# Score sets of attention as two products of 64 columns in place of four of 32: what happens to the time

## The chip, the cores and the metric

The kernel runs on one NeuronCore of a Trainium2 chip. The metric is the device time of one execution in microseconds (us), the median of three runs. In the profile PE is TensorE's products, PEld its weight loads, DVE is VectorE, ACT ScalarE, POOL GpSimd and SP SyncE.

## The reference

A pre-norm transformer layer over x of 8 sequences, 1024 tokens and 256 features, with 16 heads of 16 features, causal attention, and a mixture of 8 experts, one of which is chosen for each token:

```python
q, k, v = (jnp.einsum('bsd,hde->bhse', y, w) for w in (wq, wk, wv))
scores = jnp.einsum('bhse,bhte->bhst', q, k) / math.sqrt(HEAD) + causal
weights = jax.nn.softmax(scores, axis=-1)
attn = jnp.einsum('bhst,bhte->bshe', weights, v).reshape(...)
out = attn @ wo + x
# then a layernorm, a router (softmax over 8, argmax), and the chosen expert's
# W1 (256 x 512), gelu, W2 (512 x 256), scaled with the router's weight
```

## The kernel before

Four stages follow each other, each behind the other's barrier: `projections` (layernorm, q, k and v), `attention`, `routing` (output projection, second norm, router) and `mlp` (the experts). The change lies in `attention` alone.

Attention takes the 128 pairs of a sequence and a head in 32 groups of four heads (GROUPS, GH). q and k are held as bf16 parts, stacked along the partitions, so that one product over 96 rows (KROWS) gives scores of nearly f32 accuracy. Scores are computed twice. First with queries on the partitions, to find each row's maximum: `fill_buffer` (L912 to L940) computes a tile of 128 queries against all keys up to its diagonal into one of two double banks of PSUM, and VectorE (`largest`, L898) adds the causal mask and takes the maximum. A tile of index 4 or more has over 512 keys, and its columns go in two pieces (`t0`): the first 512, and the rest with the diagonal block at its end. The negated maxima are split into bf16 parts by GpSimd, turned by TensorE (`turn_max`, L948), copied by ScalarE and put by a DMA as three more rows under q (MROWS = 99 rows). Then `scores` (L951 to L969) computes the scores again with keys on the partitions, minus the maximum, into one of three PSUM banks (SB), and ScalarE takes the exponential of each (L846). A unit is a block of 128 keys against a half of 512 queries: UNITS lists four units of half 0 and eight of half 1. Where the unit's keys cross the diagonal (`j >= 4 * half`), products start at a later column (`skip`) and GpSimd zeroes the rest of the triangle (L787). `weigh` (L986) multiplies the exponentials with the values, one product of 32 columns a head and four heads side by side.

Everything that TensorE does in attention is 32 columns of the array wide. A 128 x n block of scores is a set of four products, each over a strip of 32 stationary columns (STRIP), which writes its own 32 partitions of PSUM.

The order on all engines is written out in PATTERN, a string with a letter for each item of a group: F is a call of `fill_buffer`, S a call of `scores` (or of `turn_max`), W one of `weigh`. STREAM lists the S items (unit, first head, heads), ITEM_ORDER the F items. All four engines walk through the same PATTERN and meet on semaphores: `filled` (4 for each set that ends a tile's row), `drained` (VectorE), `step_ready` (4 for each score step), `step_taken` (ScalarE).

Outside attention most of TensorE's products take the whole array of 128 rows and 128 columns. The exceptions are a few for the router at the end of `projections`: `turn_router` (L541 with 8 rows and 16 columns, L543 twice with 128 rows and 16 columns) lies between the products L568 and L579, and `fold_router` (L549 four times with 16 rows and 128 columns) follows the last L579.

Of the kernel before, what the change touches and what calls it, by code (L numbers as in the profile page):

```python
# [13 lines left out]
P = 128  # L14
# [26 lines left out]
STRIP = 32  # L41
# [3 lines left out]
MROWS = KROWS + PARTS  # L45
# [14 lines left out]
def wait(eng, sem, value):  # L60

    if isinstance(value, int) and value <= 0:
        return
    eng.wait_ge(sem, value)
# [539 lines left out]
STACKS = 3  # L604
SB = 3
STRIPS = P // STRIP
MASKED_FROM = 0
FEEDS, RESIDUALS = 6, 4
EAGER, INVERT_LAST = 4, 2
# [22 lines left out]

HEADS_OF = [ITEMS[k][2] if ITEMS[k][0] >= MASKED_FROM else 1 for k in ITEM_ORDER]


def parts_upto(fill):

    return fill // NI * sum(HEADS_OF) + sum(HEADS_OF[:fill % NI])
# [23 lines left out]
def attention(nc, psum, c, stacks, vrows, feed, tail, experts, resident, experts_in):  # L662


    qparts, kparts, qst, kst, stack_in = stacks
    with ExitStack() as ctx:
# [3 lines left out]
        def sem(name):  # L670
            return ctx.enter_context(nc.semaphore(name))
# [19 lines left out]
        step_ready, step_taken = sem("step_ready"), sem("step_taken")  # L691
# [5 lines left out]
        def _(sp):  # L697
# [22 lines left out]
            for group in range(GROUPS):  # L720
# [4 lines left out]
                if group + 1 < GROUPS:  # L725
                    wait(sp, pv_done, STRIPS * NU * group)
                    load_v(group + 1)
# [6 lines left out]
                if group == GROUPS - 1:  # L734
                    sp.wait_ge(pv_done, STRIPS * NU * group)
                    sp.wait_ge(tail["rsum_out"], 16 * (PAIRS - 1))
# [12 lines left out]
        def _(pool):  # L749
# [12 lines left out]
            def place(group):  # L762

                wait(pool, pv_done, STRIPS * NU * (group - 1))
                wait(pool, v_in[group % 2], 16 * (group // 2 + 1))
# [50 lines left out]
        def _(act):  # L816
            def evacuate(group, half):

                wait(act, pv_done, STRIPS * (NU * group + (4, NU)[half]))
                wait(act, oT_out[half], 16 * group)  # L820
# [9 lines left out]
            def turned_max(group, half):  # L830

                number = NUMBER[group, "m%d" % half]
                wait(act, step_ready, STRIPS * (number + 1))
                wait(act, m_in[half], 16 * group)
# [3 lines left out]
            def exponential(group, entry):  # L838
# [3 lines left out]
                if h0 == 0:  # L842

                    wait(act, pv_done, STRIPS * (NU * group + n - 2))
                wait(act, step_ready, STRIPS * (number + 1))
# [34 lines left out]
        def _(dve):  # L880
            def largest(fill):
# [6 lines left out]
                dst = mneg[:, group % 2, tile // CT].rearrange("p (h t) -> p h t", t=CT)[:, h0:h0 + n, tile % CT]  # L888
                if tile < MASKED_FROM:
                    wait(dve, filled, STRIPS * parts_upto(fill + 1))  # L890
# [19 lines left out]
        @block.tensor  # L910
        def _(pe):
            def fill_buffer(fill):  # L912

                group, k, buf = fill // NI, ITEM_ORDER[fill % NI], fill % 2
                tile, h0, n = ITEMS[k]
                slot = group % STACKS
                if fill % NI == 0:
                    wait(pe, stack_in[slot], 192 * (group // STACKS + 1))
                wait(pe, drained, parts_upto(fill - 1) if fill else 0)
                cols = (tile + 1) * P  # L920
                dst = psum[:, 2 * buf:2 * buf + 2].rearrange("p b n -> p (b n)")
                for a in range(n):
                    h = h0 + a
                    at0 = a * cols if tile < 2 else a * 512
                    q = qst[0:KROWS, slot, tile // CT, h, (tile % CT) * P:(tile % CT + 1) * P]
                    for t0 in range(0, cols, 512):
                        t1 = min(cols, t0 + 512)
                        for c0 in range(0, P, STRIP):
                            end = t1 if t1 < cols or tile < MASKED_FROM else cols - P + c0 + STRIP
                            mm = pe.matmul(dst[c0:c0 + STRIP, at0 + t0:at0 + end], q[:, c0:c0 + STRIP],  # L930
                                           kst[0:KROWS, slot, h, t0:end], start=True,
                                           stop=(t1 < cols or tile >= MASKED_FROM), skip_group_check=True)
                            if t1 == cols and tile >= MASKED_FROM:
                                mm.then_inc(filled, 1)
                    if tile < MASKED_FROM:
                        for c0 in range(0, P, STRIP):
                            mm = pe.matmul(dst[c0:c0 + STRIP, at0 + cols - P:at0 + cols], identb[:, c0:c0 + STRIP],
                                           mask[:, :], start=False, stop=True, skip_group_check=True)
                            if a == n - 1:
                                mm.then_inc(filled, 1)  # L940

            def turn_max(group, half):
                number = NUMBER[group, "m%d" % half]
                wait(pe, m_split, 2 * group + half + 1)
                wait(pe, step_taken, number + 1 - SB)
                flat = mparts[:, half].rearrange("p a m -> p (a m)")
                for c0 in range(0, 4 * GH * CT, STRIP):
                    pe.matmul(psum[c0:c0 + STRIP, 4 + number % SB, 0:P], flat[:, c0:c0 + STRIP], identb[:, :],  # L948
                              start=True, stop=True).then_inc(step_ready, STRIPS * STRIP // (4 * GH * CT))

            def scores(group, entry):  # L951
                n, h0, nh = entry
                number = NUMBER[group, entry]
                slot = group % STACKS
                half, j = UNITS[n]
                cols = columns(half, j)
                if j == 0 and h0 == 0:
                    wait(pe, m_in[half], 16 * (group + 1))

                wait(pe, step_taken, number + 1 - SB)  # L960
                for a in range(nh):
                    for c0 in range(0, P, STRIP):
                        skip = c0 if j >= 4 * half else 0
                        mm = pe.matmul(psum[c0:c0 + STRIP, 4 + number % SB, a * cols + skip:(a + 1) * cols],  # L964
                                       kst[0:MROWS, slot, h0 + a, j * P + c0:j * P + c0 + STRIP],
                                       qst[0:MROWS, slot, half, h0 + a, CH - cols + skip:CH],
                                       start=True, stop=True)
                        if a == nh - 1:
                            mm.then_inc(step_ready, 1)  # L969

            def weigh(unit):

                group, n = unit // NU, unit % NU
                half, j = UNITS[n]
                cols = columns(half, j)
                if n == 0:
                    wait(pe, v_placed, group + 1)
                if j == 0:

                    wait(pe, oT_ready, 2 * group + half)  # L980
                if j >= 4 * half:
                    wait(pe, masked, 8 * group + j + 1)
                else:
                    wait(pe, step_taken, NUMBER[group, LAST_STEP[n]] + 1)
                for h in range(GH):
                    pe.matmul(psum[32 * h:32 * h + 32, 7, CH - cols:CH], vst[:, group % 2, j, h * VW:(h + 1) * VW],  # L986
                              pT[:, n % 3, h, 0:cols], start=(j == 0), stop=(j == 4 * half + 3),
                              skip_group_check=True).then_inc(pv_done, 1)

            pe.wait_ge(pad_set, 1)  # L990
            for fill in range(LEAD):
                fill_buffer(fill)
                if fill == EARLY:
                    for half in range(2):
                        if OWNER["m%d" % half]:
                            turn_max(0, half)
            fill, unit = LEAD, -LAG
            for group in range(GROUPS):
                steps = iter(STREAM)
                for kind in PATTERN:  # L1000
                    if kind == "S":
                        entry = next(steps)
                        if entry not in OWNER:
                            scores(group, entry)
                        elif whose(entry, group) < GROUPS:
                            turn_max(whose(entry, group), int(entry[1]))
                    elif kind == "F":
                        if fill < NI * GROUPS:
                            fill_buffer(fill)
                        fill += 1  # L1010
                    else:
                        if unit >= 0:
                            weigh(unit)
                        unit += 1
            for unit in range(NU * GROUPS - LAG, NU * GROUPS):
                weigh(unit)
# [583 lines left out]
```

## Time and profile before

| | |
|---|---|
| median of 3 runs | 1531.29 us (1528.29 to 1537.97) |
| the profiled execution | 1539.82 us, span 1538.1 us |
| mean granted clock of TensorE over the span | 0.948 |
| TensorE busy (products) | 1382.8 us, 90% |
| VectorE busy | 1151.7 us, 75% |
| ScalarE busy | 951.1 us, 62% |
| GpSimd busy | 455.0 us, 30% |

The profile is of one execution; its times don't add up to the median of the runs, but stand within 0.6% of it. A product's record reaches beyond the time in which its columns enter the array, since its end is modelled, so records of products that follow each other overlap, and a group's busy time is the union of its records. An operation's mean duration is of single records.

### The profile page before, as it was taken

The page shows a single profiled execution, that of the slowest core. Times are in us where ns is not written, and L with a number is a line of the kernel's source. Part 1 is how long each engine was busy: PE and PEld are TensorE (multiplying, and loading weights), DVE is VectorE, ACT ScalarE, POOL GpSimd, SP SyncE. Part 2 cuts the span into 40 slices and gives each one's busy share as a digit, 9 for nine tenths or more (in the row PEclk, how much of TensorE's full clock was granted, in tenths as well). Part 3 has the DMA queues.
Part 4 walks back from the last instruction along what each step waited for, and adds up shares of the span by engine and source line. Part 5 has one row for each costly group of instructions (what it writes and reads, how often), then busy time and mean ns, then how long its engine had stood idle before and what let it go on. Part 6 is the DMA issues. An engine that isn't in the chain of part 4 may idle for free. (4 is left out here: it accounts for less than half of the span.)

```text
span 1538.1 us, 47978 instructions
## 1 busy us (share of the span) xinstructions
PE 1382.8 (90%) x18823; PEld 921.5 (60%) x18823; DVE 1151.7 (75%) x3248; ACT 951.1 (62%) x1884; POOL 455.0 (30%) x837
## 2 busy tenths in 40 slices
PE   5999949898999999999999999995888749999997
PEld 2665523455555555555555555552777649999996
DVE  5888839897989898988899988980788735555553
ACT  3777534787878787878788887884111125555553
POOL 3222401222222223232323222331255522222222
PEclk9999976999999999999999999997888759999999
DMA  6999696796757575857576666626576132222220
GB/s 160 281 278 293 187 217 99 160 184 133 108 87 114 81 119 82 121 88 106 91 104 101 93 105 89 106 48 202 161 244 205 57 101 68 67 75 69 69 70 25
DMA packets 212864, 194.18 MB, mean 126 GB/s; under 512 B 72861, under 2 KB 177694, under 8 KB 212512
## 3 DMA queue, kind: packets, MB, share of 16 engines
q1 hardware_dynamic: 181968, 163.66, 52.4%
q0 software_dynamic: 6528, 16.92, 3.0%
q10 hardware_dynamic: 24144, 10.52, 2.7%
q8 instruction: 151, 2.47, 0.8%
q14 instruction: 73, 0.60, 0.2%
HBM read 112.90 MB, written 78.40 MB: 124 GB/s over the span
## 5 line engine op out<-in xcount | busy, mean ns | idle before, releaser
L898 DVE CUSTOM_DVE_ANT_0 masked_row<-psum,causal 128x640 bf16<-128x640 f32 (+7 forms) x1024 | 713.4, 753 | 104.3 <-PE psum L930 95.8
L846 ACT ACTIVATE pT<-psum 128x512 f32<-128x512 f32 (+2 forms) x1248 | 619.4, 580 | 153.1 <-PE psum L964 139.4
L964 PE MATMUL psum<-qst,kst 99*32 99x512 bf16 (+15 forms) x6144 | 441.4, 316 | 16.3 <-issue 11.7
L930 PE MATMUL psum<-kst,qst 96*32 96x512 bf16 (+13 forms) x6144 | 399.2, 320 | 36.0 <-POOL mparts L754 18.2
L986 PE MATMUL psum<-pT,vst 128*32 128x512 f32 (+3 forms) x3072 | 340.6, 489 | 2.3 <-issue 1.8
L964 PEld LDWEIGHTS psum<-qst,kst 99*32 99x32 bf16 x6144 | 186.3, 95 | 207.3 <-ACT pT L846 111.0
L787 POOL TENSOR_SCALAR_AFFINE_SELECT pT<-pT 128x512 f32<-128x512 f32 x256 | 160.9, 635 | 404.3 <-ACT pT L846 404.2
L930 PEld LDWEIGHTS psum<-kst,qst 96*32 96x32 bf16 x6144 | 170.0, 97 | 157.7 <-DVE mneg L898 91.7
L1555 PE MATMUL psum<-hT_m,w1t 128*128 128x128 f32 x1152 | 142.6, 278 | 0.0
L1555 PEld LDWEIGHTS psum<-hT_m,w1t 128*128 128x128 f32 x1152 | 136.6, 195 | 0.1
L1568 PE MATMUL psum<-w_sb,gT 128*128 x576 | 136.3, 380 | 0.0
L1439 POOL DMA_INDIRECT out<-orow,token_m x72 | 70.8, 984 | 216.2 <-DVE orow L1484 216.2
L1516 ACT ACTIVATE gT<-pre 128x512 f32<-128x512 f32 x72 | 45.3, 630 | 128.9 <-DVE pre L1467 128.9
L986 PEld LDWEIGHTS psum<-pT,vst 128*32 128x32 f32 x3072 | 110.0, 110 | 20.8 <-ACT oT L821 4.9
L568 PE MATMUL psum<-yT,wqkv 128*128 128x512 f32 x256 | 116.8, 610 | 5.2 <-DVE rest L419 2.8
L1568 PEld LDWEIGHTS psum<-w_sb,gT 128*128 128x128 f32 x576 | 104.0, 191 | 11.4 <-issue 0.3
L1467 DVE TENSOR_TENSOR pre<-psum,b1s 128x512 f32<-128x512 f32 x72 | 49.8, 691 | 57.2 <-PE psum L1555 57.2
L1188 PE MATMUL psum<-wo_sb,aT 128*128 128x256 f32 x256 | 75.9, 463 | 14.6 <-DVE aT L1251 14.6
L568 PEld LDWEIGHTS psum<-yT,wqkv 128*128 128x128 f32 x256 | 50.0, 197 | 62.9 <-issue 56.9
L1478 DVE TENSOR_TENSOR o<-psum,b2s 128x256 f32<-128x256 f32 x72 | 30.6, 424 | 74.3 <-PE psum L1568 74.3
L898 DVE DVE_READ_ACCUMULATOR2_ANT mneg<- 128x1 f32 x1024 | 85.3, 83 | 0.0
L1141 POOL DMA_INDIRECT dealt<-rows,slot x64 | 67.9, 1061 | 56.6 <-DVE slot L1332 41.4
(136 smaller groups left out, 1278.9 us busy)
## 6 DMA issues: line engine op xcount, KB each, us to landing
qst<-qparts SPq DMA_DIRECT2D x192, 128.0 KB, 6.7
kst<-kparts SPq DMA_DIRECT2D x192, 128.0 KB, 7.2
attn_dram<-oT SPq DMA_DIRECT2D x64, 256.0 KB, 5.7
qparts<-parts SPq DMA_DIRECT2D x64, 192.0 KB, 4.3
kparts<-parts SPq DMA_DIRECT2D x32, 384.0 KB, 5.3
rows_m<-dealt SPq DMA_DIRECT2D x72, 130.0 KB, 2.1
xt<-L_attn_x_in SPq DMA_DIRECT2D x16, 512.0 KB, 5.5
xz_dram<-xz SPq DMA_DIRECT2D x16, 512.0 KB, 4.2
```

Source lines behind the costliest of these rows:

```text
L568: last = pe.matmul(psum[:, m], wqkv[:, m // 2, k, (m % 2) * P:(m % 2 + 1) * P], yT[:, u, k], start=(k == 0), stop=(k == DK - 1))
L787: pool.affine_select(out=part, in_=part, compare_op=ALU.is_ge, fill=0.0, base=0, pattern=[[0, GH], [1, P]], channel_multiplier=-1).then_in ...
L846: act.activation(pT[:, n % 3, h0:h0 + nh, 0:cols], psum[:, 4 + number % SB, 0:nh * cols].rearrange("p (h n) -> p h n", h=nh), ACT.Exp, sca ...
L898: dve.tensor_tensor_reduce(masked_row[:, buf, a * cols:(a + 1) * cols], flat[:, at0:at0 + cols], causal[:, S - cols:S], -1.0, 3e38, ALU.ad ...
L930: mm = pe.matmul(dst[c0:c0 + STRIP, at0 + t0:at0 + end], q[:, c0:c0 + STRIP], kst[0:KROWS, slot, h, t0:end], start=True, stop=(t1 < cols o ...
L964: mm = pe.matmul(psum[c0:c0 + STRIP, 4 + number % SB, a * cols + skip:(a + 1) * cols], kst[0:MROWS, slot, h0 + a, j * P + c0:j * P + c0 + ...
L986: pe.matmul(psum[32 * h:32 * h + 32, 7, CH - cols:CH], vst[:, group % 2, j, h * VW:(h + 1) * VW], pT[:, n % 3, h, 0:cols], start=(j == 0), ...
L1141: pool.indirect_dma_start(out=dealt[:, :], out_offset=bass.IndirectOffsetOnAxis(ap=slot[:, n % RU, t:t + 1].bitcast(U32), axis=0), in_=row ...
L1188: mm = pe.matmul(psum[:, 2 * (n % 2) + t // 2, (t % 2) * D:(t % 2 + 1) * D], aT[:, n % 2, k, t * P:(t + 1) * P], c["wo"][:, k], start=(k = ...
L1439: pool.indirect_dma_start(out=out, out_offset=bass.IndirectOffsetOnAxis(ap=token[:, u].bitcast(U32), axis=0), in_=orow[:, u], in_offset=No ...
L1555: mm = pe.matmul(psum[:, 2 + u % 2, f * P:(f + 1) * P], w1t[:, u % 2, k * FF + f * P:k * FF + (f + 1) * P], hT[:, u % 2, k], start=(k == 0 ...
L1568: mm = pe.matmul(psum[:, 4 + u % 2, 0:D], gT[:, u % 2, k], w2[:, bass.ds(e * (FK * D) + k * D, D)], start=(k == 0), stop=(k == FK - 1))
```

## The change

In `fill_buffer` the pieces of 512 columns that don't end at the diagonal (the first piece of tiles 4 to 7), and in `scores` the units whose keys lie wholly below the diagonal (half 1, j from 0 to 3), are issued as two products with 64 stationary columns each (WIDE), which write 64 partitions of PSUM each. All other sets stay at four products of 32 columns. In `scores` each product of the last head then adds `width // STRIP` to `step_ready`, so the sum stays four. The products of values and the turned maxima aren't changed.

```diff
+WIDE = 2 * STRIP
@@ fill_buffer
-                        for c0 in range(0, P, STRIP):
+                        width = STRIP if t1 == cols else WIDE
+                        for c0 in range(0, P, width):
                             end = t1 if t1 < cols or tile < MASKED_FROM else cols - P + c0 + STRIP
-                            mm = pe.matmul(dst[c0:c0 + STRIP, at0 + t0:at0 + end], q[:, c0:c0 + STRIP],
+                            mm = pe.matmul(dst[c0:c0 + width, at0 + t0:at0 + end], q[:, c0:c0 + width],
                                            kst[0:KROWS, slot, h, t0:end], start=True,
@@ scores
-                    for c0 in range(0, P, STRIP):
+                    width = STRIP if j >= 4 * half else WIDE
+                    for c0 in range(0, P, width):
                         skip = c0 if j >= 4 * half else 0
-                        mm = pe.matmul(psum[c0:c0 + STRIP, 4 + number % SB, a * cols + skip:(a + 1) * cols],
-                                       kst[0:MROWS, slot, h0 + a, j * P + c0:j * P + c0 + STRIP],
+                        mm = pe.matmul(psum[c0:c0 + width, 4 + number % SB, a * cols + skip:(a + 1) * cols],
+                                       kst[0:MROWS, slot, h0 + a, j * P + c0:j * P + c0 + width],
                                        qst[0:MROWS, slot, half, h0 + a, CH - cols + skip:CH],
                                        start=True, stop=True)
                         if a == nh - 1:
-                            mm.then_inc(step_ready, 1)
+                            mm.then_inc(step_ready, width // STRIP)
```

## Rows read from the trace of the kernel before

**Rows 1.** The page, part 1: busy us (share of the span) xinstructions.

```profile
PE 1382.8 (90%) x18823; PEld 921.5 (60%) x18823; DVE 1151.7 (75%) x3248; ACT 951.1 (62%) x1884; POOL 455.0 (30%) x837
```

**Rows 2.** Busy time by stretch, 300 to 1050 us (its first row: the columns).

```profile
core 0: us, PE busy (x) PEld busy (x) DVE busy (x) ACT busy (x) POOL busy (x), PEclk, DMA share, GB/s
...
450.00:600.00 150.00, 144.03 (x2908) 81.88 (x2902) 134.82 (x388) 122.14 (x259) 43.19 (x102) 1.00 0.65 98
...
sum 750.00, PE 716.43 PEld 405.89 DVE 655.51 ACT 607.83 POOL 213.23; mean PE 143.29 PEld 81.18 DVE 131.10 ACT 121.57 POOL 42.65
```

**Rows 3.** Single lines L930, L964: durations in ns, first and last start.

```profile
L930 PE MATMUL psum<-kst,qst x6144: 175/337/635, 226.6 to 1032.1; 96*32 96x512 bf16 x73, 96*32 96x32 bf16 x12, 96*32 96x160 bf16 x11, 96*32 96x416 bf16 x10
...
L964 PE MATMUL psum<-qst,kst x6144: 175/338/634, 250.3 to 1055.0; 99*32 99x512 bf16 x73, 99*32 99x352 bf16 x11, 99*32 99x96 bf16 x11, 99*32 99x32 bf16 x11
```

**Rows 4.** The page, costliest groups: | busy us, mean ns | idle before, releaser.

```profile
L898 DVE CUSTOM_DVE_ANT_0 masked_row<-psum,causal 128x640 bf16<-128x640 f32 (+7 forms) x1024 | 713.4, 753 | 104.3 <-PE psum L930 95.8
L846 ACT ACTIVATE pT<-psum 128x512 f32<-128x512 f32 (+2 forms) x1248 | 619.4, 580 | 153.1 <-PE psum L964 139.4
L964 PE MATMUL psum<-qst,kst 99*32 99x512 bf16 (+15 forms) x6144 | 441.4, 316 | 16.3 <-issue 11.7
L930 PE MATMUL psum<-kst,qst 96*32 96x512 bf16 (+13 forms) x6144 | 399.2, 320 | 36.0 <-POOL mparts L754 18.2
L986 PE MATMUL psum<-pT,vst 128*32 128x512 f32 (+3 forms) x3072 | 340.6, 489 | 2.3 <-issue 1.8
```

**Rows 5.** Waits, 300 to 1050 us: total us, times, longest us.

```profile
ACT pT L846 <- PE psum L964: 125.6, 214, 2.7
...
DVE masked_row L898 <- PE psum L930: 72.1, 110, 2.8
```

**Rows 6.** Timeline, 600.1 to 603.3 us: start us, us, engine, line, operation, xcount.

```profile
600.63 0.33 PEld L964 LDWEIGHTS psum<-qst,kst 99*32 99x32 bf16 x8
600.75 0.61 PE L964 MATMUL psum<-qst,kst 99*32 99x512 bf16 x8
...
601.58 0.39 PE L964 MATMUL psum<-qst,kst 99*32 99x512 bf16 x4
```

**Rows 7.** Groups with shapes kept apart: rows*columns of the weights, then operand; | busy us, mean ns.

```profile
L986 PE MATMUL psum<-pT,vst 128*32 128x512 f32 x1536 | 215.7, 596 | 2.0 <-issue 1.8
...
L568 PE MATMUL psum<-yT,wqkv 128*128 128x512 f32 x256 | 116.8, 610 | 5.2 <-DVE rest L419 2.8 <-ACT yT L470 2.3
...
L948 PEld LDWEIGHTS psum<-identb,mparts 128*32 128x32 bf16 x128 | 8.4, 94 | 24.3 <-issue 24.3
...
L1226 PEld LDWEIGHTS psum<-chosen,ones 128*128 128x128 bf16 x96 | 3.6, 97 | 0.0
```

**Rows 8.** Timeline of PE, then of PEld, 203.3 to 204.6 us.

```profile
203.00 1.02 PE L568 MATMUL psum<-yT,wqkv 128*128 128x512 f32 x2
203.95 0.17 PE L541 MATMUL psum<-ident,wgq 8*16 8x8 f32 x1
204.06 0.39 PE L543 MATMUL psum<-ident,wred 128*16 128x128 f32 x2
204.28 0.60 PE L579 MATMUL psum<-wqkv,yT 128*128 128x256 f32 x2
...
203.95 0.08 PEld L541 LDWEIGHTS psum<-ident,wgq 8*16 8x16 f32 x1 [0.76 <-issue]
204.06 0.10 PEld L543 LDWEIGHTS psum<-ident,wred 128*16 128x16 f32 x2
204.17 0.52 PEld L579 LDWEIGHTS psum<-wqkv,yT 128*128 128x128 f32 x3
```

**Rows 9.** Timeline, 207.2 to 208.5 us, and the single line L384.

```profile
206.87 1.03 PE L579 MATMUL psum<-wqkv,yT 128*128 128x256 f32 x4
...
207.83 0.52 PEld L549 LDWEIGHTS psum<-wgT,wredT 16*128 16x128 f32 x4 [0.33 <-issue]
207.83 0.61 PE L549 MATMUL psum<-wgT,wredT 16*128 16x8 f32 x4
...
L384 DVE COPY wredT<-psum x1: 402/402/402, 206.8 to 206.8; 16x256 f32<-16x256 f32 x1
```

## The prediction

> **What bounds the kernel now.** I read the page's busy shares first [rows 1]: TensorE 1382.8 us of 1538.1, VectorE 1151.7, ScalarE 951.1. That is an average over four stages, and the change touches one of them, attention. So I went to the stretches [rows 2]. From 300 to 1050 us TensorE is busy 716.4 of 750 us, VectorE 655.5 and ScalarE 607.8, and in the stretch shown TensorE's granted clock is 1.00, its upper level of 2.4 GHz. Nearly all of attention lies there: its first score product starts at 226.6 us, its last at 1055.0 us [rows 3].
>
> Next the costliest groups, to see what each engine does and what it waits for [rows 4]. VectorE's one operation (L898) waited 95.8 us for TensorE's L930; ScalarE's exponentials (L846) waited 139.4 us for L964. The three TensorE lines together sat idle 36.0 + 16.3 + 2.3 = 54.6 us, of which 18.2 us is one wait, for the pad that GpSimd sets before the first product. That leaves 36 us of idle in 6144 + 6144 + 3072 products. The waits in time tell the same [rows 5]: the two other engines wait for TensorE's results, 125.6 and 72.1 us.
>
> But "busy" is not yet "streaming", as a product's record runs on after its last column has gone in. The timeline shows the real rhythm [rows 6]. Eight products of L964, two sets of four, take 0.61 us together while one lasts 0.38 to 0.39: the second set begins some 0.22 us after the first, which is 512 columns at 2.4 GHz (0.213 us). Hence the four products of a set run side by side, each in its own strip of 32 array columns, and the sets follow each other without a gap. The weight loads of both sets begin at 600.63, before the first product at 600.75: they lie under the products before. So TensorE bounds attention, at the rate at which columns enter the array. VectorE, at 655.5 of 750 us, has some 12% to spare: it follows and doesn't set the pace, so time added between TensorE's sets stretches the stage.
>
> **The change, part by part.** *Which sets.* Per group of four heads there are 48 sets of L930 and 48 of L964. Wide become the first 512 columns of tiles 4 to 7 in L930 (4 tiles x 4 heads = 16) and units 4 to 7 in L964 (16), so 32 x 32 groups = 1024 sets, all of 512 columns. Each loses two loads and two products, 2048 of each.
>
> *What a wide set streams.* Still 512 columns, still side by side, now in two halves. No row shows a 64-column bf16 product. The nearest say that width isn't time [rows 7]: 512 f32 columns took 596 ns at a width of 32 (L986) and 610 at 128 (L568). So 0.213 us stays: a gain of 0. The load of 64 bf16 columns lies between 94 ns (32 columns) and 97 (128) [rows 7], and it is hidden under the set ahead as before. Were it not, 1024 x 0.097 = 99 us.
>
> *What the fewer instructions give.* The 4096 fewer loads and products lie under streaming columns, and the cover is the 0.213 us of the set ahead, so 0. At most they could end the idle put down to issue, 11.7 us at L964 [rows 4] and the little there is of it at L930: some 17 us. Half of the semaphore signals go too (one product adds 2), under the same bound. VectorE, ScalarE and GpSimd keep every instruction; no DMA moves, and no wait is added or moved past another.
>
> *What is added: changes of the array's shape.* This is the one new thing. Today every product of attention is 32 columns wide: L930, L964, L986 and the turned maxima (L948). Afterwards the array alternates between 32 and 64. A wide set of L930 always has its own diagonal set behind it, so each of the 16 ends in a change back. Of the 16 wide sets of L964 in a group, those that PATTERN puts right ahead of a wide L930 set join its run; the others make 4 runs of their own. So 20 runs a group, 40 changes, 1280 in 32 groups, less one as the very first set is wide: 1279.
>
> *What a change of shape costs.* The trace has no change between 32 and 64. It has four changes of another kind, at the router's small products. First [rows 8]: the last two products of L568 take 1.02 us, of which 0.59 is the last one's record, so it starts at 203.43 and streams, at the 0.43 us of its neighbours, until 203.86. The next load (L541, 8 rows and 16 columns, after 128 x 128) starts at 203.95: 0.09 us with nothing entering the array, and no load taken ahead. Then L541 to L543 (8 rows to 128): 8 columns, which are over at once, and the next load at 204.06, 0.10 us later. Third [rows 9]: four products of L579 take 1.03 us with 0.38 for the last, so it starts at 207.52 and streams 0.22 until 207.74. The load of L549 (16 rows) starts at 207.83, again 0.09 late, though its input (wredT) was copied at 206.8 + 0.4 = 207.2. The fourth says the opposite [rows 8]: from L543 (128 x 16) to L579 (128 x 128) the load starts at 204.17, together with L543's second product, and the product at 204.28, as that one's 128 columns are through. Nothing is lost. So three changes cost 0.09 to 0.10 us each and one cost 0.
>
> The three that cost changed the rows, one of them the columns too; the free one changed columns only, from narrow to wide. Ours changes columns only, both ways, with products in flight in the other strips. That is why I keep both ends: 0, and from above a full emptying, the part of the record after the stream (0.38 - 0.213 = 0.17 us) plus an unhidden load (0.097) = 0.26. I take 0.10. It is what three of four changes show, and the free one left a single narrow product for the whole array, where no strip but the first was in use; ours has every strip streaming when the shape changes.
>
> The Trainium skill ("TensorEngine Tiling (Array Packing)", Key Properties) says that a change of tiling mode, not of the tile alone, drains TensorE. It would settle the disagreement of the rows against this change: by it all 1279 changes cost (1641 us), by the free row none (1531 us).
>
> *The sum.* 1279 x 0.10 = 128 us. A change that falls where TensorE waits for another engine anyway costs nothing; of the 36 us of such idle [rows 4] I count half, 18 us, as many sets at which waits stand don't change shape. 128 - 18 = +110 us. The durations are of an execution with a span of 1538.1 us (1539.8 in all), 0.5% over the median of 1531.3; a sum of such small terms carries over, so 1531 + 110 = 1641 us. The wait that ends later is VectorE's for L930 and ScalarE's for L964.
>
> **Rivals.** *A: the change of shape is free* (as from L543 to L579). Then streaming, which bounds, is the same, and the time is 1531, with at most a few us either way. For it: the only row with columns alone. Against: that row is one, from narrow to wide, with one strip in use. *B: it costs in one direction only* (back to narrow, the one not seen as free): 640 x 0.10 = 64, less 12 absorbed, gives 1583. *C: full emptying with an unhidden load,* 0.26 us: 333 - 18 = 315, so 1846. Against it: the gaps of [rows 8, 9] are measured and smaller. *D, faster:* changes are free and TensorE's issue was what cost the idle at L930 and L964; halving the instructions of a third of the sets returns up to 17 us: 1514. It decides only if a change costs under 17 / 1279 = 0.013 us. Against it: loads run ahead of products by more than 0.1 us [rows 6], so issue isn't late there.
>
> **How the numbers follow.** The forecast (0.10 us each, both ways) 0.58; B 0.10; C 0.08; A 0.20; D 0.04. The forecast's own range is 1590 to 1700: below, 0.07 us a change and twice the absorption; above, 0.13 us, as an emptying also waits for the longest of a diagonal set's four strips (they end 32 columns, 13 ns, apart) and the four restart one behind the other. A has too much chance to be left out, so the range is 1526 to 1700; outside are C, D and the tails, some 0.17. A measurement of this kernel tells about 1% (15 us) from no change. Slower by more: 0.58 + 0.10 + 0.08 = 0.76; within: 0.20; faster: 0.04.
>
> **What would show it.** 5120 products in L930 and in L964 each. Right: loads at the changes start about 0.09 us after the last column instead of under it; the last L964 product near 1165 us instead of 1055; VectorE in mid-attention busy some 0.78 to 0.80 of the time instead of 0.90; the waits on L930 and L964 grown; the routing and expert stages as long as before. Wrong: loads that still run under the set ahead at each change, or a wide product that lasts longer than 0.38 us. A gap of another size mis-sizes the term and not the mechanism.

## The result, and the profile after

| | before | after |
|---|---|---|
| median | 1533.26 us (1528.29 to 1537.97, 4 runs) | 1640.28 us (1636.82 to 1641.62, 4 runs) |
| ratio | 1 | 1.0683, 95% interval 1.0634 to 1.0733 |
| span of the profiled execution | 1538.1 us | 1639.9 us |
| TensorE products | 18823 | 16775 |
| first to last score product | 226.6 to 1055.0 us | 225.6 to 1162.6 us |

The median before is of four executions here; the one ahead of the prediction was of three. The change makes the kernel 107 us slower, and all of it lies in attention: from 828 to 937 us between the first and the last score product, 109 us. What comes before and after that stretch took 710 us before and 703 after.

The page of the changed kernel, parts 1 and 5 (the line numbers are 1 to 3 higher than before: L932 was L930, L967 was L964, L989 was L986, L950 was L948, L899 was L898, L847 was L846):

```profile
PE 1508.6 (92%) x16775; PEld 830.9 (51%) x16775; DVE 1163.4 (71%) x3248; ACT 971.1 (59%) x1884; POOL 456.1 (28%) x837
...
L899 DVE CUSTOM_DVE_ANT_0 masked_row<-psum,causal 128x640 bf16<-128x640 f32 (+7 forms) x1024 | 724.4, 754 | 200.8 <-PE psum L932 200.0
L847 ACT ACTIVATE pT<-psum 128x512 f32<-128x512 f32 (+2 forms) x1248 | 637.8, 568 | 229.7 <-PE psum L967 202.7
L932 PE MATMUL psum<-kst,qst 96*64 96x512 bf16 (+15 forms) x5120 | 445.4, 313 | 26.7 <-POOL mparts L755 18.3
L967 PE MATMUL psum<-qst,kst 99*64 99x512 bf16 (+16 forms) x5120 | 409.9, 304 | 4.4 <-ACT pT L847 1.5
L932 PEld LDWEIGHTS psum<-kst,qst 96*32 96x32 bf16 (+1 forms) x5120 | 154.8, 98 | 359.6 <-issue 218.4
```

These answer to [rows 1, 4]. TensorE has 2048 products fewer and is recorded busy for 126 us more. VectorE's and ScalarE's operations are as long as they were (754 and 568 ns, against 753 and 580), and it is their waiting for TensorE that grew: 95.8 to 200.0 us, and 139.4 to 202.7 us. The last line is the new thing. Weight loads of L932 now wait 218.4 us for "issue", that is for nothing which the profile shows. In the kernel before it was 12.1 us:

```profile
L930 PEld LDWEIGHTS psum<-kst,qst 96*32 96x32 bf16 x6144 | 170.0, 97 | 157.7 <-DVE mneg L898 91.7 <-POOL mparts L754 18.3 <-issue 12.1
```

The stretches answer to [rows 2]. VectorE falls from 134.82 to 120.02 busy us of 150, a share of 0.80, and TensorE's granted clock stays at 1.00, so the clock has no part in what this stretch lost:

```profile
450.00:600.00 150.00, 148.49 (x2228) 57.47 (x2230) 120.02 (x336) 109.96 (x225) 38.86 (x93) 1.00 0.56 83
```

A single change of width shows where the time goes. The timeline of the changed kernel, 601.3 to 602.5 us:

```profile
601.39 0.39 PE L967 MATMUL psum<-qst,kst 99*32 99x512 bf16 x4
...
601.95 0.11 PEld L932 LDWEIGHTS psum<-kst,qst 96*64 96x64 bf16 x2 [0.45 <-DVE mneg L899]
601.95 0.68 PE L932 MATMUL psum<-kst,qst 96*64 96x512 bf16 x6 [0.17 <-DVE mneg L899]
...
602.28 0.10 PEld L932 LDWEIGHTS psum<-kst,qst 96*32 96x32 bf16 x4 [0.23 <-issue]
```

The wide set of 512 columns starts at 601.95. Its columns take 0.213 us, so with its own load in the open they are in at about 602.19. The loads of the narrow set behind it wait for no semaphore, yet they start at 602.28, when in [rows 6] loads started 0.12 us ahead of the products they belong to. I read this as the array being emptied, with nothing loaded ahead meanwhile. The change to wide at 601.95 shows no cost of its own, as TensorE waited for VectorE there (`<-DVE mneg`); such places are where a change can be absorbed.

The same can be worked out for all products of attention from their single records: the start of each, less the latest time at which columns of earlier ones were still entering (start plus columns at 2.4 GHz, twice that for a record of f32, as the 0.43 us between products of 512 f32 columns in [rows 8] shows). It gives the time in which the array took in nothing:

```
                           at changes of shape                        elsewhere   all
                           to wide            back to narrow          us          us
before                     -                  -                       92.8        93
changed kernel             639 x, median 96   640 x, median 120 ns    39.6        190
  its changes, us          74.6               76.2
```

So 1279 changes cost 150.8 us, 0.118 us each, and 53 us of idle that was there before is gone. The net is 98 us of the 109.

### The profile page after: what moved, and what is told of

Read it like the earlier page. It is cut to its first block and busy times, and to the rows that moved or that the text cites. A ratio compares the mean times of both kernels' runs of the same rounds, so it can differ in the third digit from the quotient of the medians.

```text
span 1639.9 us, 44362 instructions
## 1 busy us (share of the span) xinstructions
PE 1508.6 (92%) x16775; PEld 830.9 (51%) x16775; DVE 1163.4 (71%) x3248; ACT 971.1 (59%) x1884; POOL 456.1 (28%) x837
## 5 line engine op out<-in xcount | busy, mean ns | idle before, releaser
L899 DVE CUSTOM_DVE_ANT_0 masked_row<-psum,causal 128x640 bf16<-128x640 f32 (+7 forms) x1024 | 724.4, 754 | 200.8 <-PE psum L932 200.0
L847 ACT ACTIVATE pT<-psum 128x512 f32<-128x512 f32 (+2 forms) x1248 | 637.8, 568 | 229.7 <-PE psum L967 202.7
L932 PE MATMUL psum<-kst,qst 96*64 96x512 bf16 (+15 forms) x5120 | 445.4, 313 | 26.7 <-POOL mparts L755 18.3
L967 PE MATMUL psum<-qst,kst 99*64 99x512 bf16 (+16 forms) x5120 | 409.9, 304 | 4.4 <-ACT pT L847 1.5
L932 PEld LDWEIGHTS psum<-kst,qst 96*32 96x32 bf16 (+1 forms) x5120 | 154.8, 98 | 359.6 <-issue 218.4
L989 PE MATMUL psum<-pT,vst 128*32 128x512 f32 (+3 forms) x3072 | 333.7, 490 | 2.5 <-issue 1.9
L967 PEld LDWEIGHTS psum<-qst,kst 99*32 99x32 bf16 (+1 forms) x5120 | 158.8, 98 | 191.2 <-issue 117.3
L989 PEld LDWEIGHTS psum<-pT,vst 128*32 128x32 f32 x3072 | 92.2, 110 | 28.8 <-issue 13.5
L899 DVE DVE_READ_ACCUMULATOR2_ANT mneg<- 128x1 f32 x1024 | 85.1, 83 | 0.0
```

Of the source, the lines that this page charges most:

```text
L847: act.activation(pT[:, n % 3, h0:h0 + nh, 0:cols], psum[:, 4 + number % SB, 0:nh * cols].rearrange("p (h n) -> p h n", h=nh), ACT.Exp, sca ...
L899: dve.tensor_tensor_reduce(masked_row[:, buf, a * cols:(a + 1) * cols], flat[:, at0:at0 + cols], causal[:, S - cols:S], -1.0, 3e38, ALU.ad ...
L932: mm = pe.matmul(dst[c0:c0 + width, at0 + t0:at0 + end], q[:, c0:c0 + width], kst[0:KROWS, slot, h, t0:end], start=True, stop=(t1 < cols o ...
L967: mm = pe.matmul(psum[c0:c0 + width, 4 + number % SB, a * cols + skip:(a + 1) * cols], kst[0:MROWS, slot, h0 + a, j * P + c0:j * P + c0 + ...
```

## The experiments

Theory 1 is the forecast's: the cost lies at each change of the array's shape, whatever the width of the products beside it. Rival 2, which the result left open, is that products of 64 columns cost more in themselves. Every run is compared with the kernel before on the same chip.

**Only the maxima wide, and only the score steps wide.**

```diff
  # maxima only: in scores
-                    width = STRIP if j >= 4 * half else WIDE
+                    width = STRIP
  # score steps only: in fill_buffer
-                        width = STRIP if t1 == cols else WIDE
+                        width = STRIP
```

> Only the sets of the row maxima (tiles 4 to 7, 512 sets) are issued as two products of 64 columns; all score steps stay at four of 32. The order of TensorE's sets then has 1023 changes of width in place of 1279. Theory 1 (each change of width empties the array, a gap of about 0.12 us, of which the idle that was there before takes back a third, so 0.084 us net as in the changed kernel: 107 us over 1279): 1023 x 0.084 = +86 us over the kernel before, and load gaps only at these changes. Rival 2 (the wide product is slow in itself, wherever it stands): half of the 1024 wide sets, so +54 us. Rival 3 (only the change that stands inside a score step matters, by what it does to ScalarE): about 0.

> Only the score steps of units 4 to 7 (512 sets) are issued as two products of 64 columns; the sets of the row maxima stay at four of 32. Wide sets now often follow each other, so there are 628 changes of width. Theory 1 (cost at the changes, 0.084 us net each): +53 us over the kernel before. Rival 2 (cost in the wide sets): half of the wide sets, +54 us, the same as it says for the maxima alone; the two runs together tell them apart, as theory 1 wants a ratio of 1023 to 628 and rival 2 of 1 to 1. Rival 3: the whole +107 us.

Measured: 1610.95 us (1.0518, 1.0465 to 1.0572) and 1588.62 us (1.0382, 1.0322 to 1.0442), against 1531.23: +80 and +57 us for the same number of wide sets. Neither is near 0 or 107 us, so rival 3 is out. The ratio is 1.4, between the 1.6 of theory 1 and the 1.0 of rival 2, and the two intervals allow anything from 1.05 to 1.8, so these runs alone hardly decide it; for each change it is 0.078 and 0.091 us. The idle by single records gives the 23 us between the two runs. The changes cost 126.6 us in 1023 (0.124 each) and 64.0 in 628 (0.102), but with wide maxima the idle elsewhere falls from 92.8 to 31.0 us and with wide score steps only to 70.7. That is a net of 65 and 42 us. Some 15 us of either run lie in no gap.

**All score sets wide.** Diagonal sets and turned maxima too; only the values stay in strips of 32.

```diff
-                        width = STRIP if t1 == cols else WIDE
+                        width = WIDE
-                            end = ... else cols - P + c0 + STRIP
+                            end = ... else cols - P + c0 + width
-                                mm.then_inc(filled, 1)
+                                mm.then_inc(filled, width // STRIP)
  # scores
-                    width = STRIP if j >= 4 * half else WIDE
+                    width = WIDE
  # turn_max: one product of 64 columns, which adds 4, in place of two that add 2
```

> All sets of both score computations, diagonal ones too, and the turned maxima are issued as products of 64 columns; only the value products stay at 32. There are three times as many wide sets (3072) and fewer changes: two around each of the 384 value items, less those at the ends and where two stand together, 763. Theory 1: 763 x 0.084 = +64 us over the kernel before, 40 us less than the changed kernel has added, plus a few us, as a diagonal set in two halves leaves strips idle for longer. Rival 2 (cost in the wide sets): 3 x 107 = +320 us.

Measured: 1590.55 us, ratio 1.0357 (1.0315 to 1.0399), +59 us. This decides against rival 2: three times the wide sets, and 48 us less lost than in the changed kernel. It is less clean as a measure of a change. The records have 762 changes with 77 us of idle, and 47 us elsewhere, so the gaps account for 31 of the 59 us. The other 28 us lie in time in which columns enter; that these are the diagonal sets, which leave strips unused for longer in two halves than in four strips, is not shown. The rows of the 512-column products, shapes kept apart:

```profile
L932 PE MATMUL psum<-kst,qst 96*64 96x512 bf16 x1280 | 282.4, 393 | 21.0 <-POOL mparts L755 18.2 <-DVE mneg L899 2.3
...
L967 PE MATMUL psum<-qst,kst 99*64 99x512 bf16 x1280 | 272.2, 385 | 3.0 <-ACT pT L847 1.2
```

In the changed kernel the first of them has a mean of 403 ns, and the single records of both lines fall into two heaps there: some 1250 of about 403 ns, which stand right behind a change (2 in each of 640 runs), and some 760 of about 380, as at 32 columns (390 and 383 in the kernel before). A wide product that follows a wide one is no longer than a narrow one.

**The full width of 128.**

```diff
-WIDE = 2 * STRIP
+WIDE = 4 * STRIP
```

> The same sets as in the changed kernel, but each as one product of 128 columns in place of two of 64; so 1279 changes between 32 and 128 columns. Theory 1 (any change of the array's width empties it, in both directions): +107 us over the kernel before, as with 64. The row of the kernel before in which the change from 128 x 16 to 128 x 128 cost nothing would, if it holds here, free the 640 changes from narrow to wide: about +55 us, and the loads of 96 x 128 would then begin under the products ahead of them, while those of 96 x 32 behind a wide set begin 0.09 us after its last column.

Measured: 1629.21 us, ratio 1.0624 (1.0582 to 1.0666), +98 us. Both directions cost, 640 gaps with a median of 106 ns back to narrow and 639 of 98 ns to wide. The timeline of loads of this kernel, 601.3 to 602.6 us:

```profile
601.90 0.10 PEld L932 LDWEIGHTS psum<-kst,qst 96*32 96x32 bf16 x4 [0.42 <-issue]
...
602.50 0.10 PEld L967 LDWEIGHTS psum<-qst,kst 99*128 99x128 bf16 x1 [0.41 <-issue]
```

The second is a change from narrow to the full width, and its load too waits 0.41 us for nothing that the profile shows. So the free change of [rows 8] isn't a rule. Against the kernel before, it lost 9 us less than with 64 columns (98 and 107); the two intervals overlap, so the difference isn't certain. It would fit the load that a change leaves uncovered: the gap behind a wide set is 106 ns in place of 120, and 640 x 0.014 = 9 us.

**A change of shape by itself.** The kernel before, with one small product of 8 moving columns ahead of each unit's first score step, into columns of PSUM that the step overwrites. It is made 32, 64 and 128 columns wide, and 32 wide with only 32 rows.

```diff
                 wait(pe, step_taken, number + 1 - SB)
+                if h0 == 0:
+                    pe.matmul(psum[0:W, 4 + number % SB, 0:8], kst[0:ROWS, slot, h0, j * P:j * P + W],
+                              qst[0:ROWS, slot, half, h0, CH - cols:CH - cols + 8], start=True, stop=True)
                 for a in range(nh):
```

> The kernel before, with one small product of 32 stationary and 8 moving columns put ahead of each unit's first score step (384 of them), into PSUM columns that the step itself then overwrites. This is the control: it adds a load and a product but no change of width. Theory 1: +0 to +4 us (8 columns are 3 ns, and a place in strip 0's queue). Rival (more instructions or a lost head start of a strip cost by themselves): +20 us or more.

> As the control, but the small product has 64 stationary columns (still 8 moving ones), so it brings two changes of width with it, 768 in all, and almost nothing to stream. Theory 1: 768 x 0.084 = +64 us over the kernel before (up to 768 x 0.118 = +91 if no idle absorbs any). Rival 2 (the cost lies in streaming 512 columns at a width of 64): as the control, under +5 us.

> As the control, but the small product has 128 stationary columns: 768 changes between 32 and 128 columns. Theory 1: as with 64, +64 us. If a change from narrow to wide is free at 128 columns: about half, +32 us.

> As the control (32 stationary columns), but the small product takes only 32 rows of q and k in place of 99: the array changes its rows and not its width, 768 times. It tells whether a change of rows costs the same as a change of columns, as the three gaps of 0.09 to 0.10 us of the kernel before were all at changes of rows. Theory 1 (the kind of change doesn't matter): +64 us. Rival (rows cost, columns cost more or less than rows): anything clearly off +64 us.

| small product | median, us | ratio (95% interval) | over 1534.21, us | less the control |
|---|---|---|---|---|
| 99 rows, 32 columns | 1539.69 | 1.0045 (1.0019 to 1.0071) | +5.5 | 0 |
| 99 rows, 64 columns | 1598.05 | 1.0440 (1.0390 to 1.0490) | +63.8 | +58.3 |
| 99 rows, 128 columns | 1594.60 | 1.0409 (1.0359 to 1.0459) | +60.4 | +54.9 |
| 32 rows, 32 columns | 1592.77 | 1.0412 (1.0360 to 1.0465) | +58.6 | +53.1 |

384 products with 8 columns each, and each kind that differs in shape from its neighbours costs ten times the kind that doesn't. 58.3 / 768 = 0.076 us for each change. Nothing is streamed here that could account for it, and the widths hardly differ: the intervals of the three last runs overlap. The rows of this small product and its load, first in the control and then at 64 columns:

```profile
L962 PE MATMUL psum<-qst,kst 99*32 99x8 bf16 x384 | 66.1, 172 | 2.9 <-ACT mT L835 0.9 <-DMA qst<-mT 0.3
L962 PEld LDWEIGHTS psum<-qst,kst 99*32 99x32 bf16 x384 | 36.4, 95 | 50.1 <-ACT pT L846 31.5 <-issue 5.9 <-DMA qst<-mT 1.5
```

```profile
L962 PE MATMUL psum<-qst,kst 99*64 99x8 bf16 x384 | 74.2, 193 | 2.4 <-ACT mT L835 0.7
L962 PEld LDWEIGHTS psum<-qst,kst 99*64 99x64 bf16 x384 | 40.8, 106 | 180.3 <-ACT pT L846 137.6 <-issue 39.3 <-ACT mT L835 2.6
```

The product is 21 ns longer in its record and the load 11, some 12 us in 384. What grew is the idle ahead of the load: 50.1 to 180.3 us. By single records the gaps are 94 ns (median) into the small product and 120, 107 and 102 ns out of it, for 64 columns, 128 columns and 32 rows.

**Why one change was free.** L543, from which TensorE went on to L579 without a gap [rows 8], is a transpose. Its shape, 128 rows of f32 and 16 columns, is put in the same place, once as an ordinary product and once as a transpose.

```diff
+                if h0 == 0:
+                    pe.matmul(psum[0:16, 4 + number % SB, 0:P], c["ident"][:, 0:16], c["ident"][:, :], start=True, stop=True)
  # and in the other run
+                    pe.transpose(psum[0:16, 4 + number % SB, 0:P], c["ident"][:, 0:16], c["ident"][:, :])
```

> The kernel before, with one f32 product of 128 rows, 16 stationary and 128 moving columns (the identity with itself) ahead of each unit's first score step, overwritten by that step: the shape of L543, but an ordinary product and no transpose. It streams 0.107 us in strip 0 while the other strips go on. If 16 stationary columns of an ordinary product take a strip as 32 do, there is no change of shape and no gap: the streaming alone, at most 384 x 0.107 = 41 us, about +25 us. If 16 columns count as another shape: +25 and 768 changes at 0.08, about +85 us.

> As the run with the ordinary f32 product of 128 x 16, but issued as a transpose, as L543 of the projections is. It is to explain the one change that cost nothing, from L543 to L579. Theory 4: an f32 transpose isn't run in a strip but on the whole array, so from L543 to the 128 x 128 products of L579 no shape changed; then in attention each transpose is a change there and back, with gaps of 0.09 us and more on both sides, and the time is 768 x 0.08 = +60 us over the ordinary product's. Rival: the change from 16 to 128 columns was free for another reason (a single strip in use); then the transpose costs what the ordinary product costs.

Measured: 1600.95 us (1.0441, 1.0390 to 1.0492) and 1621.79 us (1.0565, 1.0525 to 1.0604), +68 and +89 us over 1533.26. The times miss both forecasts, since the ordinary f32 product is issued as two products and the transpose as one, which I hadn't counted. The rows of the ordinary product and, from the other run, of the transpose:

```profile
L962 PE MATMUL psum<-ident 128*16 128x128 f32 x768 | 148.0, 274 | 1.9
```

```profile
L962 PE MATMUL psum<-ident 128*16 128x128 f32 x384 | 106.6, 278 | 3.5 <-issue 1.7
```

The ordinary one streams up to 384 x 2 x 0.107 = 82 us, the transpose half of that, and still the transpose costs 21 us more. By single records the array took in nothing for 138 us of attention with the transpose, and for 86 us with the ordinary product. The timelines show why. In the run with the ordinary product (loads, 601.4 to 602.0 us) its load and those of the bf16 score products start side by side, under value products that are still streaming:

```profile
601.45 0.09 PEld L962 LDWEIGHTS psum<-ident 128*16 128x16 f32 x1 [0.32 <-ACT pT L846]
601.45 0.10 PEld L966 LDWEIGHTS psum<-qst,kst 99*32 99x32 bf16 x3
```

With the transpose (products, then loads, 600.4 to 601.3 us) there is a gap on either side:

```profile
600.83 0.28 PE L962 MATMUL psum<-ident 128*16 128x128 f32 x1
601.03 0.61 PE L966 MATMUL psum<-qst,kst 99*32 99x512 bf16 x8
...
600.82 0.09 PEld L962 LDWEIGHTS psum<-ident 128*16 128x16 f32 x1 [0.39 <-issue]
601.03 0.34 PEld L966 LDWEIGHTS psum<-qst,kst 99*32 99x32 bf16 x12
```

The transpose has 0.107 us of columns, from 600.83 to 600.93, and the next loads start at 601.03. Over all 384 the gaps are 95 ns (median) ahead of it and 99 behind, 83 us in all. So a 16-column f32 transpose counts as another shape than a strip of 32, while the ordinary product of the same rows and columns doesn't. It follows that from L543 to the 128 x 128 products of L579 the shape did not change, and there was nothing to be free. L541 is a transpose too, so by the same reading the three changes that did cost, [rows 8, 9], were changes of rows alone. The Trainium skill ("TensorEngine Tiling (Array Packing)", Gotcha 2: Feature Incompatibilities) has column tiling and the transpose mode of f32 as exclusive of each other; the two runs agree, with gaps of 95 and 99 ns against none.

## Why the prediction was right, and where it was off

*What bounds.* Right. TensorE's added time appears as VectorE's and ScalarE's waiting, and neither of them hides it. VectorE's share fell to 0.80, where 0.78 to 0.80 was forecast, and the last score product came at 1162.6 us for a forecast of 1165.

*A wide set streams no longer.* Right: 380 ns of record behind another wide set. But the text also named a wide product above 0.38 us as a sign against itself, and 1250 records show 403. That is the load left uncovered by the change ahead of it, and no slower streaming, as the run with all sets wide shows.

*Fewer instructions give nothing.* Not measured by itself. The small product of 32 columns, a load and a product more, cost 5.5 us in 384, 14 ns each; 2048 times that would be 29 us. But it is one product in a single strip, put ahead of a set, while the 2048 that went were half of a set in all strips, so the two needn't be worth the same. What speaks for a gain near nothing is that the gaps give the added time without one, as the sum below shows.

*1279 changes.* The records have 1279.

*0.10 us for each.* The mechanism is right, the size was low: 0.118 us, with medians of 96 ns into a wide set and 120 out of it. The emptying was read from [rows 8, 9] at its true size, 96 to 97 ns by single records. That it could be carried over was luck in part: those were changes of rows, and that a change of columns costs the same was shown only by the small products. Missing was the load, which nothing covers after an emptying: 64 columns made the first product's record 23 ns longer. What the Trainium skill ("TensorEngine Tiling (Array Packing)", Key Properties) says of the drain at a change of tiling mode holds here, with these numbers.

*Which way the disagreeing row pointed.* I kept the free change as a rival at 0.20 and explained it by a single strip in use. That reason was wrong. The row was no change of shape at all, so nothing in the trace spoke for rivals A, B or D.

*18 us absorbed.* This is the term that failed. I took the idle of TensorE from the idle of product records, 36 us. A record runs 0.17 us beyond its last column and so covers such gaps: the array took in nothing for 93 us, and 53 of these went, nearly three times the 18 that I subtracted. "The sets follow each other without a gap" was true of the stretch I showed and not of the stage.

*The sum.* 1279 x 0.118 = 151, less 53, gives 98; with 11 us that lie in no gap at all (the narrow product behind a change too has its load uncovered, some 9 ns in 640 places, 6 us; the rest is open) it is the 109 us of attention. Forecast: 128 - 18 = 110. The cost was 23 us too low and the absorbed idle 35 us too low, 11 us had no term, and the three cancelled. That the time was met within 1 us is luck; and the range, 1526 to 1700, was wide enough to hold a change that costs nothing.

*Still open.* That the 53 us are idle which TensorE spent waiting for VectorE and ScalarE, and which went because those got ahead, is argued. Two things bear on it. By single records 40 of the 53 us were in gaps longer than 0.2 us. And in the run with the small product of 64 columns, which has no instruction fewer, the idle away from the changes falls too, from 93 to 55 us, while in the control it stays at 92; so such idle goes without fewer instructions. No run took the waits away by themselves to show the rest.

## What to carry to other kernels

On TensorE the shape of the array is a state, and a change of it between two products cost some 0.1 us plus the uncovered load in every kind tried here: rows or columns, to wide or to narrow. So before halving instructions by making some products wider, count how often the order of the work would switch, and give products that interleave one shape; here that was the faster way even at four times the instructions of a full-width product. An idle read from product records is a lower bound; take it from starts and columns.

## What the runs showed that I had not expected

- A transpose of f32 with 16 stationary columns behaves as a full-width product (gaps of 95 and 99 ns beside strips of 32, none beside 128 x 128), an ordinary f32 product of the same form as one in a strip.
- A change of rows (32 in place of 99, at 32 columns) costs as much as a change of columns: 53 us against 55 and 58 for 384 pairs.
- Not every difference is a change of shape. In the attention of the kernel before, products of 32 columns over 96, 99 and 128 rows, some in bf16 and some in f32, take turns some 2500 times, and the median gap between them is 0.
- The gap behind a product of 128 columns is slightly shorter than behind one of 64: 107 against 120 ns.
- The added time divided by the number of changes was 0.077 to 0.091 us in five kernels with 628 to 1279 of them. It isn't a constant: with all score sets wide about half of it lies outside the gaps.
